# DeepFM kernel: which quads of embedding rows come by single-row DMAs, in which order quads are taken, and where the per-block sums stand on VectorE

**Profile.** One profiled execution on the slowest core, in us unless ns is written; L12 is line 12 of the kernel. 1 busy time (PEld: TensorE's weight loads), 2 busy tenths in 40 slices (PEclk: granted clock), 3 DMA queues, 4 the chain that ended last, 5 costly groups with the idle time before them and its releaser, 6 DMA issues.

```text
span 140.1 us, 8427 instructions
## 1 busy us (share of the span) xinstructions
PE 103.9 (74%) x3472; PEld 90.5 (65%) x3472; DVE 69.6 (50%) x376; ACT 16.0 (11%) x82; POOL 95.7 (68%) x105
## 2 busy tenths in 40 slices
PE   2004955979797989698979797979696895989762
PEld 1003834868786878686878686867585673877652
DVE  1502152226483648364847383646565462656461
ACT  0000410010103010301030103010211030020210
POOL 0677877778777787777777777777777777787000
PEclk9999996589999999999999999999999999999999
DMA  0789999111111111112111111111111111111000
GB/s 6 188 272 394 376 363 295 39 15 22 20 17 23 22 15 20 17 17 22 20 16 20 16 20 22 19 18 15 20 19 20 16 17 19 17 19 19 10 5 1
DMA packets 7465, 8.72 MB, mean 62 GB/s; under 512 B 3158, under 2 KB 5543, under 8 KB 7427
## 3 DMA queue, kind: packets, MB, share of 16 engines
q10 hardware_dynamic: 3047, 6.33, 13.3%
q0 software_dynamic: 3232, 1.71, 10.9%
q1 hardware_dynamic: 1148, 0.15, 0.8%
HBM read 8.18 MB, written 0.00 MB: 58 GB/s over the span
## 4 chain that ended last, share of the span: by engine, by line
POOL 60%; issue 21%; PE 10%; DMA 4%; DVE 4%; POOLq 0%; ACT 0%; DVEq 0%
POOL quad_rows L205 55%; POOL pair_rows L205 5%; PE ps L381 4%; PE ps L357 4%; DMA quad_rows<-table,row_id 2%; DMA slot<-slots 2%; PE ps L393 1%; DVE h_t L311 1%; DVE r L308 1%; DVE r L330 0%; DVE x_t L261 0%; DVE part L288 0%; DVE part L280 0%; DVE h_t L324 0%; DVE r L322 0%
## 5 line engine op out<-in xcount | busy, mean ns | idle before, releaser
L205 POOL DMA_INDIRECT quad_rows<-table,row_id x93 | 87.8, 944 | 28.4 <-issue 28.4
L357 PE MATMUL ps<-w_sb,x_t 128*32 128x128 f32 (+1 forms) x1792 | 64.3, 285 | 24.8 <-DVE x_t L261 15.3
L357 PEld LDWEIGHTS ps<-w_sb,x_t 128*32 128x32 f32 (+1 forms) x1792 | 50.7, 114 | 32.7 <-DVE x_t L261 19.7
L381 PE MATMUL ps<-w_sb,h_t 128*32 128x128 f32 x1024 | 33.3, 282 | 6.9 <-DVE h_t L311 3.6
L381 PEld LDWEIGHTS ps<-w_sb,h_t 128*32 128x32 f32 x1024 | 28.7, 113 | 11.4 <-issue 9.7
L261 DVE STREAM_TRANSPOSE x_t<-quad_rows 128x32 f32<-128x32 f32 x96 | 16.7, 191 | 13.6 <-DMA quad_rows<-table,row_id 11.9
L308 DVE TENSOR_SCALAR r<-ps 128x128 f32<-128x128 f32 x32 | 8.7, 272 | 15.7 <-PE ps L357 15.7
L393 PE MATMUL ps<-w_sb,h_t 128*32 128x64 f32 x512 | 11.3, 225 | 0.9 <-DVE h_t L324 0.6
L205 POOL DMA_INDIRECT pair_rows<-table,row_id x8 | 7.7, 961 | 5.6 <-DVE row_id L238 3.5
L322 DVE TENSOR_SCALAR r<-ps 128x128 f32<-128x128 f32 x16 | 4.6, 286 | 13.0 <-PE ps L381 13.0
L311 DVE STREAM_TRANSPOSE h_t<-r 128x128 f32<-128x128 f32 x32 | 10.0, 312 | 1.1
(11 more groups left out here) (38 smaller groups left out, 47.2 us busy)
## 6 DMA issues: line engine op xcount, KB each, us to landing
quad_rows<-table SPq DMA_DIRECT2D x288, 0.1 KB
w_sb<-w ACTq DMA_DIRECT2D x7, 512.0 KB, 10.2
w_sb<-w ACTq DMA_DIRECT2D x2, 1024.0 KB
quad_rows<-table ACTq DMA_DIRECT2D x96, 0.1 KB
quad_rows<-table,row_id POOLq DMA_INDIRECT x93, 2.7
w_sb<-w ACTq DMA_DIRECT2D x1, 312.0 KB
pair_rows<-table,row_id POOLq DMA_INDIRECT x8, 3.9
spread<-spreads ACTq DMA_DIRECT2D x1, 128.0 KB, 11.1
```

Of the source, the lines that this page charges most:

```text
L205: pool.indirect_dma_start(out=dst, out_offset=None, in_=table, in_offset=bass.IndirectOffsetOnAxis(ap=row_id[:, at:at + 1], axis=0),).then ...
L357: mm = nc.tensor.matmul(in_quarter(l0_out[n % 2][half], j), x_t[0:rows_, k, cols[n]], quarter(w0_sb[0:rows_, k, :], j)[:, some], start=(i ...
L381: mm = nc.tensor.matmul(in_quarter(l1_out, j), h1_t[:, n, c, :], quarter(w1_sb[:, c, :], j), start=False, stop=(c == M1 - 1), skip_group_c ...
```

**Old kernel.**

- Time, median of 3 runs: 142.52 us (142.24 to 142.69)
- The profiled execution: own time, span: 141.94 us, 140.1 us
- TensorE busy (PE): 103.9 us, 74% of the span
- VectorE busy (DVE): 69.6 us, 50%
- GpSimd busy (POOL): 95.7 us, 68%
- Chain that ended last, by engine: POOL 60%, issue 21%, PE 10%, DMA 4%, DVE 4%
- First relu (L308) of blocks 13, 14, 15 starts: 119.31, 126.05, 133.07 us

**Task.**

```python
emb = emb_tables[f_idx, x_sparse]          # 2048 x 26 x 32
lin = lin_tables[f_idx, x_sparse]          # 2048 x 26
linear_logit = lin.sum(axis=1)
s = emb.sum(axis=1)
fm_logit = 0.5 * ((s * s).sum(axis=-1) - (emb * emb).sum(axis=(1, 2)))
h = jnp.concatenate([emb.reshape(emb.shape[0], F * D), x_dense], axis=1)   # 832 + 13
h = jax.nn.relu(h @ W0 + b0)               # 1024
h = jax.nn.relu(h @ W1 + b1)               # 512
h = jax.nn.relu(h @ W2 + b2)               # 256
dnn_logit = (h @ Wout + bout)[:, 0]
return jax.nn.sigmoid(linear_logit + fm_logit + dnn_logit)
```

**Modification.** Four quads are now listed for the single-row DMAs, (4, 5), (4, 9), (4, 13) and (4, 15); of (4, 5) GpSimd still gathers the first 64 rows. SyncE and ScalarE issue the rows in other portions. In a block with a listed quad, that quad comes right behind the tail slice, on GpSimd, VectorE and TensorE; where it comes wholly by rows, VectorE and TensorE take it one step earlier in the loop, TensorE ahead of layer 1 of the block before. On VectorE the bias copy for layer 2 and `finish_part` of a block move to the next pass of the loop, ahead of the turns; in the last block `finish_part` moves ahead of the wait for layer 2.

```diff
@@ -16,15 +16,32 @@
 QUADS = 6
 SLICES = QUADS + 1
 TAIL_SLICE = QUADS
-ORDER = [TAIL_SLICE] + list(range(QUADS))
 BLOCKS = 16
 RING = 4
 QUARTERS = P // BLOCK
-BY_ROW = ((4, 7), (4, 11), (4, 15))
+BY_ROW = ((4, 5), (4, 9), (4, 13), (4, 15))
+POOL_SHARE = {(4, 5): 64}
 LOADED = 32
 BATCHES = len(BY_ROW) * P // LOADED
-SP_ROWS = [(unit * P + a, n) for unit in range(3) for a, n in ((0, 32), (32, 32), (64, 32))]
-ACT_ROWS = {2 * n + 1: (n // 2 * P + 96 + n % 2 * 16, 16) for n in range(6)}
+SP_ROWS = [(64, 32)] + [(unit * P + a, n) for unit in range(1, 4) for a, n in ((0, 32), (32, 32), (64, 16))]
+ACT_ROWS = {0: [(96, 16)], 1: [(112, 16)]}
+ACT_ROWS |= {2 + n: [(P + n // 3 * P + 80 + n % 3 * 16, 16)] for n in range(9)}
+
+
+def by_gather(q, b):
+
+    return (q, b) not in BY_ROW or (q, b) in POOL_SHARE
+
+
+def slice_order(b):
+
+    early = [q for q in range(QUADS) if (q, b) in BY_ROW]
+    return [TAIL_SLICE] + early + [q for q in range(QUADS) if q not in early]
+
+
+def slices_before(b):
+
+    return 1 + sum(not by_gather(q, b) for q in range(QUADS))
 
 
 def gather_order():
@@ -33,7 +50,7 @@
     for b in range(BLOCKS):
         if b % 2 == 1 and b != BLOCKS - 1:
             order.append((TAIL_SLICE, b // 2 + 1))
-        order += [(q, b) for q in range(QUADS) if (q, b) not in BY_ROW]
+        order += [(q, b) for q in slice_order(b)[1:] if by_gather(q, b)]
     return order
 
 
@@ -201,10 +218,10 @@
 
         @block.gpsimd
         def _(pool):
-            def gather(done, dst, at):
+            def gather(done, dst, at, some=P):
                 pool.indirect_dma_start(
-                    out=dst, out_offset=None, in_=table,
-                    in_offset=bass.IndirectOffsetOnAxis(ap=row_id[:, at:at + 1], axis=0),
+                    out=dst[0:some], out_offset=None, in_=table,
+                    in_offset=bass.IndirectOffsetOnAxis(ap=row_id[0:some, at:at + 1], axis=0),
                 ).then_inc(done, 16)
 
             pool.wait_ge(ids_ready, 1)
@@ -214,9 +231,9 @@
                 if k == TAIL_SLICE:
                     gather(pair_gathered[b], pair_rows[:, b, :], at)
                 else:
-                    if k == 0 and b >= RING:
+                    if b >= RING and k == next(q for q in slice_order(b)[1:] if by_gather(q, b)):
                         pool.wait_ge(x_ready[b - RING], SLICES)
-                    gather(gathered[b % RING][k], quad_rows[:, k, b, :], at)
+                    gather(gathered[b % RING][k], quad_rows[:, k, b, :], at, POOL_SHARE.get((k, b), P))
 
         @block.vector
         def _(dve):
@@ -251,12 +268,13 @@
             row_ids(1, slice(FIRST, GATHERS))
             nc.vector.memset(s_sq[:], 0.0).then_inc(zeroed, 1)
 
-            def turn_quads(n, quads):
-                for q in quads:
+            def turn_quads(n, places):
+                for i in places:
+                    q = slice_order(n)[i]
                     if (q, n) in BY_ROW:
-                        dve.wait_ge(row_landed[BY_ROW.index((q, n))], P * 16)
-                    else:
-                        before = sum((q, b) not in BY_ROW for b in range(n % RING, n, RING))
+                        dve.wait_ge(row_landed[BY_ROW.index((q, n))], (P - POOL_SHARE.get((q, n), 0)) * 16)
+                    if by_gather(q, n):
+                        before = sum(by_gather(q, b) for b in range(n % RING, n, RING))
                         dve.wait_ge(gathered[n % RING][q], before * 16 + 16)
                     nc.vector.transpose(x_t[:, q, cols[n]], quad_rows[:, q, n, 0:D]
                                         ).then_inc(x_ready[n], 1)
@@ -296,7 +314,7 @@
                                         ).then_inc(x_ready[n + h], 1)
 
             turn_pair(0)
-            turn_quads(0, range(QUADS))
+            turn_quads(0, range(1, SLICES))
             dve.wait_ge(spread_loaded, 16)
             dve.wait_ge(opened, 2)
             nc.vector.tensor_copy(l1_out, l1_bias).then_inc(l1_biased, 1)
@@ -311,13 +329,18 @@
                     nc.vector.transpose(h1_t[:, n, part_ * M1 // 2:(part_ + 1) * M1 // 2, :],
                                         r1[:, n, part_ * P:(part_ + 1) * P].rearrange("p (c i) -> p c i", i=BLOCK)
                                         ).then_inc(h1_t_ready, 1)
-                if more:
+                if n > 0:
+                    dve.wait_ge(dnn_ready, n)
+                    nc.vector.tensor_copy(l2_out, l2_bias).then_inc(l2_biased, 1)
+                    finish_part(n - 1)
+                if more:
+                    early = slices_before(n + 1)
                     if n % 2 == 0 and n + 2 < BLOCKS:
                         turn_pair(n + 2)
-                    turn_quads(n + 1, [0])
+                    turn_quads(n + 1, range(1, early + 1))
                 sum_block(n)
                 if more:
-                    turn_quads(n + 1, [1])
+                    turn_quads(n + 1, [early + 1])
                 dve.wait_ge(l1_done, n + 1)
                 nc.vector.tensor_scalar(r2[:, n, :], l1_out, 0.0, None, ALU.max).then_inc(r2_ready, 1)
                 dve.wait_ge(r2_ready, n + 1)
@@ -325,16 +348,14 @@
                                     ).then_inc(h2_t_ready, 1)
                 if more:
                     nc.vector.tensor_copy(l1_out, l1_bias).then_inc(l1_biased, 1)
-                    turn_quads(n + 1, [2])
+                    turn_quads(n + 1, [early + 2])
+                else:
+                    finish_part(n)
                 dve.wait_ge(l2_done, n + 1)
                 nc.vector.scalar_tensor_tensor(r3[:, n, :], l2_out, 0.0, out_weight, ALU.max, ALU.mult,
                                                accum_out=dnn[:, n:n + 1]).then_inc(dnn_ready, 1)
                 if more:
-                    dve.wait_ge(dnn_ready, n + 1)
-                    nc.vector.tensor_copy(l2_out, l2_bias).then_inc(l2_biased, 1)
-                finish_part(n)
-                if more:
-                    turn_quads(n + 1, [3, 4, 5])
+                    turn_quads(n + 1, range(early + 3, SLICES))
 
         @block.tensor
         def _(pe):
@@ -346,7 +367,7 @@
 
             def l0_slices(n, places):
                 for i in places:
-                    k = ORDER[i]
+                    k = slice_order(n)[i]
                     rows_ = TAIL if k == TAIL_SLICE else P
                     if n == 0:
                         pe.wait_ge(w0_loaded[k], 16)
@@ -420,17 +441,18 @@
             l0_slices(0, range(SLICES))
             for n in range(BLOCKS):
                 more = n + 1 < BLOCKS
-                if more:
-                    l0_slices(n + 1, [0])
+                early = slices_before(n + 1)
+                if more:
+                    l0_slices(n + 1, range(early))
                 l1_all(n)
                 if more:
-                    l0_slices(n + 1, [1, 2])
+                    l0_slices(n + 1, range(early, early + 2))
                 if n > 0:
                     logits(n - 1)
                 sum_features(n)
                 l2_all(n)
                 if more:
-                    l0_slices(n + 1, [3, 4, 5, 6])
+                    l0_slices(n + 1, range(early + 2, SLICES))
             logits(BLOCKS - 1)
 
         @block.scalar
@@ -464,13 +486,15 @@
                 nc.scalar.activation(quad_squares[:, n], quad_rows[:, :, n, 0:D], ACT.Square,
                                      accum_out=quad_sq[:, n:n + 1]).then_inc(squares_ready, 1)
                 if n == 0:
+                    for first, count in ACT_ROWS.get(n, []):
+                        fetch_rows(act, mybir.EngineType.Activation, first, count)
                     act.wait_ge(zeroed, 1)
                 else:
                     sigmoid(n - 1)
                 act.wait_ge(s_done, n + 1)
                 nc.scalar.activation(s_sq[0:BLOCK, cols[n]], s_out, ACT.Square).then_inc(s_sq_ready, 1)
-                if n in ACT_ROWS:
-                    fetch_rows(act, mybir.EngineType.Activation, *ACT_ROWS[n])
+                for first, count in ACT_ROWS.get(n, []) if n > 0 else []:
+                    fetch_rows(act, mybir.EngineType.Activation, first, count)
             sigmoid(BLOCKS - 1)
```

More of the change, by code:

```diff
@@ L489, with gather_slots @@
     table = np.concatenate([emb, lin[:, :, None]], axis=2).reshape(features * vocab, d + 1)
-    def by_gather(x):
+    def gather_slots(x):
         x = x.reshape(blocks, BLOCK, features).transpose(0, 2, 1)
@@ L501 @@
     first_row = np.broadcast_to(np.arange(0, features * vocab, vocab, dtype=np.int32), (batch, features))
-    slots = np.stack([by_gather(np.asarray(r_x_sparse)), by_gather(first_row)], axis=1)
+    slots = np.stack([gather_slots(np.asarray(r_x_sparse)), gather_slots(first_row)], axis=1)
     def by_row(x):
```

**Effect.** The edit cost 0.84% of the run time.

The changed kernel takes 143.81 us (median, 142.80 to 146.20) against 142.47 us before, measured together. The ratio is 1.0084, with a 95% interval of 1.0053 to 1.0114: slower by 0.84%, about 1.2 us. The ratio leaves out disturbed runs, of which the changed kernel had more; with them the two medians lie 1.3 us apart. The profiled execution took 143.76 us, with a span of 142.0 us against 140.1; that of before took 141.94 us, so the spans lie 1.9 us apart.

The account below looks back on a forecast made before the run. GpSimd's gathers were taken to bound the kernel up to block 13, then the serial chain of TensorE and VectorE. Terms: -0.15 + 0.35 - 0.35 = about -0.15 us, so 142.4 us; 8 in 10 for 141.6 to 143.1 us.

Parts of the forecast that it names:

- the stream of gathers: GpSimd's gathers, one every 1.25 us: block 12's last comes one place later, time given back only in block 13.
- the earlier stream: GpSimd's gathers coming earlier through the halved gather: 0.3 us taken, of which perhaps 0.15 us survives.
- The half gather: On GpSimd, quad (4, 5): at most 0.47 us of 0.94 us saved if half takes half as long; 0.3 us taken.
- The wait in front of layer 1: TensorE before block 15's layer 1, waiting for VectorE's turn of the row quad: start 1.6 us later, net 0.35 us lost.
- Block 13 pays the same: Block 13 loses the same net 0.35 us as block 15, leaving perhaps 0.15 us of the earlier stream.
- The end: After block 15, only the logit's last matmul waits for layer 3: about 0.35 us of TensorE's 0.70 us wait go.

**Why the prediction was wrong.**

It forecast 142.4 us, no change that matters, and the kernel became 1.2 us slower. The main step that failed is the one on the stream of gathers: "block 12's last gather comes one place (1.25 us) later and the stream gives its time back only in block 13", with the earlier stream worth 0.15 us. It moved the starts and held the landings at what they were before, though the change nearly doubled what ScalarE issues, from 96 to 176 single rows. A second step was mis-sized: for block 13 the row quad's slice, taken ahead of layer 1, was put at 0.35 us net and cost 1.0 to 1.4 us (below).

**Main cause.** The gathers of block 12 land 2 us later, because SyncE and ScalarE together now transfer 4.45 single rows a us instead of 3.75, and the early slice (the row quad's, which TensorE now waits for and multiplies in front of layer 1) makes the chain behind them too long to take that up. Each of the two, taken away alone, took the loss away.

Block 12's last quad could be turned at 113.21 us instead of 109.69, 3.52 us later. Of these, 1.56 us are the later start of its gather (106.45 to 108.01 us): the one place of 1.25 us that was forecast, and 0.31 us where the forecast had the stream earlier. The other 1.96 us are its landing (3.22 to 5.18 us), which the prediction did not have. Mean time from start to landing in blocks 7 to 12 rose from 2.82 to 4.85 us, nearly all of it in the last of the sixteen completion marks that each gather posts. With the changed order and three of the changed quads, but only 384 single rows, issued as before, it was 2.83 us and the kernel took 142.04 us (0.9983 of before). With the rows of the change in the old order, it was 4.79 us and the kernel took 143.00 us (1.0055). With the old kernel untouched but for ScalarE issuing in every block (4.7 rows a us), it was 4.08 us: it is the pace of the two queues together that does it.

**Why it was not taken up.** Block 14's own gathers let its first relu start no earlier than about 125.9 us: in the two kernels of the new order with punctual landings its last quad is turned at 125.13 and 125.21 us, as soon as it has landed, and the relu starts at 125.89 and 125.97 us (before: 126.05). In the changed kernel blocks 13 and 14 take 7.82 and 6.13 us, from one first relu to the next, so block 12's relu had to start by about 126.0 - 13.95 = 112.1 us; it started at 114.22, and block 14's at 128.17, some 2.2 us late. That is the loss, less what the end gave back. Of the 7.82 us, 1.4 go with the early slice: in the changed kernel without that slice (the row quad then comes in the next quad's place) the same step took 6.42 us, block 14's relu started at 126.48 us in spite of equally late landings, and the kernel took 141.27 us (0.9935). The two parts therefore work together: the rows alone cost 0.55%, the order alone gains 0.47%, and both cost 0.84% (intervals of 0.3 to 0.4% on each). The changed kernel with a punctual block 12 and all of its 448 single rows was not reached: issuing ScalarE's portions a block earlier made the landings later still (6.68 us) and left the time at 143.82 us.

**The half gather.** Forecast at 0.3 us if half a gather takes half as long. It took 0.91 us instead of 0.94, so 0.03 us. Halving the rows hardly changed GpSimd's time here. This was a miss, but a small one.

**The wait in front of layer 1.** Forecast for block 15: layer 1 starts 1.6 us later, measured from its relu. Before it started 0.79 us behind the relu (126.84 - 126.05), now 2.29 us (130.46 - 128.17): 1.5 us. The step from block 14's relu to block 15's grew from 7.02 to 7.19 us, where 0.35 us were forecast. For block 15 the mechanism was right and the size a little high. "Block 13 pays the same" was wrong: there VectorE also turns a pair (0.44 us) ahead of the row quad, layer 1 starts 2.75 us behind the relu, and the step takes 7.82 us, against 6.42 us without the early slice and 6.79 us with the rows alone in the old order. Nor do the terms add up: 0.3 us of earlier stream less 0.35 us in block 13 leaves nothing, where the forecast kept 0.15 us.

**The end.** Forecast to gain 0.35 us. From block 15's relu to the end of the span it took 6.6 us (142.0 - 135.36) instead of 7.0 (140.1 - 133.07): mechanism and size right.

**A gain that was left out.** Moving the bias copy and the sums off the stretch between layer 2 and the last turns was counted for block 15 (0.54 us), but shows in block 14 too, where no slice is taken early: its step fell from 6.74 us (6.89 with the rows alone) to 6.13 us. It is hidden while gathers set the pace. With the rows of before, the new order takes 141.48 us (0.9953).

A gather's late mark is one of sixteen (4.85 us, the fifteenth 2.63), and in the trace each single row is one packet of 132 bytes with one 4-byte mark, where a gather has sixteen packets. By the Trainium skill, page "DMA: Bandwidth & Descriptors", section "Why a DMA increments its semaphore by 16 and not by 1", a transfer runs on up to 16 DMA engines that each post their own mark, and one from SyncE or ScalarE that uses fewer of them takes the lowest-numbered. The traces agree in so far as one mark alone is late. That all single rows pile up on one engine, and that the gather's late packet waits there, is a reading and not shown: the traces do not name the engine of a packet, and in the changed kernel the single rows themselves were not late (0.9 us from issue to transfer).

**What to carry to other kernels.**

Work taken off one queue lands on others that share the transfers: before counting the issue slots it frees, ask whether the bulk transfers will still land as fast, and look at the landing times, not only at the issue times. A late landing costs only where the compute behind it has no slack before the next thing that sets the pace, so compare the steps of the last blocks with the time the stream gives them. Taking a slice of work ahead of a dependent stage is no gain if the engine then idles for its input in front of that stage, as it did here in block 13.

**What the runs showed of the hardware.**

- Single-row transfers of 132 bytes delay a gather through one of its sixteen marks, and the delay builds up. With 16 rows from ScalarE in every second block beside SyncE's steady stream (one in 0.39 us; together 3.55 to 3.75 rows a us), the last mark comes at 2.8 us; in every block (4.45 to 4.7 rows a us), at 4.1 to 4.8 us; with one more portion at the start, at 6.7 us. In blocks 14 and 15, when ScalarE has ended, it is back at 2.6 to 2.9 us.
- An indirect gather of 64 rows takes GpSimd 0.91 us, one of 128 rows 0.94 us.
- TensorE's granted clock fell to the lower of its two levels (0.5, 1.2 GHz) inside the changed kernel, from 107.0 to 110.4 us; block 11's layer 1 took 3.57 us instead of 1.96. In the 4 us before, TensorE had been busy for 2.8 us, waiting for late quads. The kernel of before was busy for 2.9 us of 4 at 108 us and kept the full clock, and the two kernels of the new order with punctual landings had such a stretch as well (from 81.7 and from 112.2 us), so it is not bound to the late landings. Windows of the changed kernel (us, then busy PE, PEld, DVE, ACT, POOL with counts, granted clock, DMA share, GB/s):

```profile
100.00:104.00 4.00, 2.78 (x106) 1.96 (x95) 1.65 (x11) 0.92 (x6) 3.04 (x4) 1.00 0.16 18
104.00:108.00 4.00, 2.82 (x72) 2.31 (x76) 1.93 (x11) 0.00 (x0) 2.83 (x3) 0.88 0.13 18
108.00:112.00 4.00, 4.00 (x128) 3.98 (x123) 1.49 (x8) 0.82 (x4) 3.08 (x4) 0.70 0.13 17
```

It is not the cause of the loss: the kernel with the rows alone kept the full clock there and had block 12's relu at 114.27 us, against 114.22. And the four executions of the changed kernel with a mean granted clock of 0.974 to 0.976, that of before, took 143.09 to 143.81 us. The same windows of the kernel with the rows alone:

```profile
104.00:108.00 4.00, 2.87 (x93) 2.35 (x94) 2.15 (x11) 0.00 (x0) 3.02 (x4) 1.00 0.12 14
108.00:112.00 4.00, 2.98 (x120) 2.52 (x110) 1.53 (x10) 0.82 (x4) 3.09 (x4) 1.00 0.20 24
```
